# A two-layer model kernel on 8 cores: constant bf16 products on TensorE while it waits

**Trace summary.** The page is one execution under the profiler, slowest core; times in us unless marked ns, Lnnn a source line. Parts: engine busy times, 40 slices in busy tenths (PEclk is TensorE's granted clock), DMA queues, the critical chain, the costliest instruction groups (busy, mean ns, idle before and its releaser), DMA issues. The chain is left out here.

```text
span 732.4 us, 9755 instructions; the slowest of 8 cores (721.5 to 732.4 us)
## 1 busy us (share of the span) xinstructions
PE 607.3 (83%) x3518; PEld 534.5 (73%) x3518; DVE 430.6 (59%) x995; ACT 358.5 (49%) x905; POOL 75.4 (10%) x86
## 2 busy tenths in 40 slices
PE   5578998898978974967958898899789887875997
PEld 4458897887867973856847887788778786774876
DVE  2386647747746332122286697979797968573331
ACT  2374784685493353131265446646564755442410
POOL 0112022013004002000000400130012001200000
PEclk9799999999998797989887896999699978987999
DMA  7830300300000000700258111031001000102200
GB/s 170 260 102 1 101 1 30 102 0 30 2 1 30 1 1 1 212 1 0 36 115 238 22 44 36 1 102 58 16 0 44 2 1 7 37 1 75 90 1 14
DMA packets 40235, 36.33 MB, mean 50 GB/s; under 512 B 15305, under 2 KB 30492, under 8 KB 40188
## 3 DMA queue, kind: packets, MB, share of 16 engines
q1 hardware_dynamic: 40188, 35.72, 17.8%
HBM read 35.45 MB, written 0.26 MB: 49 GB/s over the span
## 5 line engine op out<-in xcount | busy, mean ns | idle before, releaser
L2578 DVE SCALAR_TENSOR_TENSOR s_act_in<-psum,s_conv_all,s_act_in 128x255 f32<-128x255 f32 (+2 forms) x192 | 79.2, 477 | 10.7 <-ACT s_act_in L2374 10.3
L1168 DVE SCALAR_TENSOR_TENSOR d_qkv<-d_pre,d_conv_all,d_qkv 128x256 f32<-128x256 f32 x144 | 62.2, 494 | 18.0 <-ACT d_qkv L1027 17.4
L2210 PE MATMUL psum<-s_sq,s_lefts 128*128 128x128 f32 x224 | 43.8, 356 | 14.8 <-DVE s_sq L2689 14.6
L2210 PEld LDWEIGHTS psum<-s_sq,s_lefts 128*128 128x128 f32 x224 | 38.9, 252 | 18.6 <-issue 13.5
L1212 DVE COPY_PREDICATED d_X<-square_mats,psum 128x256 f32<-128x256 uint32 x40 | 19.6, 500 | 27.8 <-PE psum L884 21.1
L2143 PE MATMUL psum<-s_pairs_level,s_uj 128*128 128x128 f32 x224 | 31.4, 281 | 4.6 <-DVE psum L2639 2.4
L2399 ACT ACTIVATE s_uj<-psum 128x512 f32<-128x512 f32 x28 | 16.8, 600 | 34.8 <-PE psum L2111 34.4
L2143 PEld LDWEIGHTS psum<-s_pairs_level,s_uj 128*128 128x128 f32 x224 | 28.4, 194 | 6.5 <-ACT s_uj L2399 3.3
L2374 ACT ACTIVATE s_act_in<-psum,s_conv_all 128x256 f32<-128x256 f32 x64 | 25.0, 483 | 15.5 <-PE psum L2094 15.5
L1057 ACT ACTIVATE d_y<-psum 128x256 f32<-128x256 f32 x48 | 18.0, 382 | 28.9 <-PE psum L861 25.6
L2824 POOL TENSOR_TENSOR s_own_pairs<-s_pairs,square_mats 128x1024 f32<-128x1024 f32 x4 | 9.7, 2432 | 210.0 <-DVE s_left_end L2620 210.0
(11 more groups left out here) (372 smaller groups left out, 1521.6 us busy)
## 6 DMA issues: line engine op xcount, KB each, us to landing
ahead<-L_ffn_routed_w SPq DMA_DIRECT2D x2, 1408.0 KB, 12.7
h_w_in<-L_attn_wq SPq DMA_DIRECT2D x4, 512.0 KB, 4.2
h_w_in<-L_attn_wk SPq DMA_DIRECT2D x4, 512.0 KB, 6.2
h_w_in<-L_attn_wv SPq DMA_DIRECT2D x4, 512.0 KB, 7.2
h_w_o<-L_attn_wo SPq DMA_DIRECT2D x4, 512.0 KB, 3.5
h_w_in<-L_attn_Wk SPq DMA_DIRECT2D x4, 512.0 KB, 5.0
h_w_in<-L_attn_Ww SPq DMA_DIRECT2D x4, 512.0 KB, 5.5
h_w_in<-L_attn_Wq SPq DMA_DIRECT2D x4, 512.0 KB, 3.7
```

Of the source, the lines that this page charges most:

```text
L1168: nc.vector.scalar_tensor_tensor(to, pre[:, w, h, at:at + T], conv_all[:, w, tap, m * HG + h:m * HG + h + 1], to, ALU.mult, ALU.add).then_ ...
L2210: last = nc.tensor.matmul(bank_of(r, 5 - l % 2), lefts[:, l, r, :], right_pair(aT[:, half * HG, :], r % 2 * P, BANK_KIND, l), start=True, ...
L2578: nc.vector.scalar_tensor_tensor(to, x, conv_all[:, min(w, V), m * HG + h, tap:tap + 1], to, ALU.mult, ALU.add).then_inc(conv_step, 1)
```

**Starting point.**

| | before |
|---|---|
| time, median of 3 runs (lowest to highest) | 744.0 us (738.2 to 754.58) |
| span of the profiled execution, slowest core (5) | 732.4 us |
| spans of the 8 cores in it | 721.5 to 732.4 us |
| mean granted TensorE clock, core 5 | 0.904 |
| mean granted clock by die | 0.913 and 0.916 |
| busy of core 5: TensorE products / weight loads | 607.3 us (83%) / 534.5 us (73%) |
| busy of core 5: VectorE / ScalarE / GpSimd | 430.6 us (59%) / 358.5 us (49%) / 75.4 us (10%) |

**Reference program.**

```python
# layer 0, attention: 16 heads of 128, delta rule over the 256 tokens
h = rmsnorm(x, ln1_w)
q, k, v = (silu(causal_conv4(h @ w)) for w in (wq, wk, wv))   # q, k: l2-normed per head
S = S * exp(g_t); S = S + beta_t * k_t (x) (v_t - k_t S); o_t = q_t S
x1 = x + (rmsnorm(o) * silu(h @ wga @ wgb)) @ wo
h2 = rmsnorm(x1, ln2_w)
x = layernorm(x + x1 + (silu(h2 @ w_gate) * (h2 @ w_up)) @ w_down)
# layer 0, second feed-forward: int8 weights with a scale for each output column
x = layernorm(x + ((silu((x @ w_gate8) * s_gate) * ((x @ w_up8) * s_up)) @ w_down8) * s_down)
# layer 1, attention: 16 heads, 128 slots each, gated
q, k, v, w = (silu(conv4(x @ W)) for W in (Wq, Wk, Wv, Ww))   # w: l2-normed per head
Sk = Sk * g_t + k_t (x) bw_t;  Sv = Sv * g_t + bw_t (x) v_t
o_t = softmax(q_t Sk * scale) Sv
x = layernorm(x + (rmsnorm(o) * norm_w * sigmoid(gate)) @ Wo)
# layer 1, feed-forward: 2 shared and top 4 of 16 routed experts of width 176
x = layernorm(x + moe(x))
```

**Modification.** A bf16 tile of ones is set once by GpSimd. `keep_busy` issues products of it (128x128 weights, 512 moving columns) into a PSUM bank that nothing reads at that point. Calls stand in TensorE's stream at the places below; in one place the wait for `pairs_ready` also moves ahead of the transposes of the output. All arithmetic of the result stays. Some 190 of these products run in all.

```diff
--- before.py
+++ after.py
@@ -64,6 +64,13 @@
     return np.ascontiguousarray(squares), np.ascontiguousarray(same_blocks), expert.view(np.int32)
 
 
+def keep_busy(c, bank, count):
+
+    for _ in range(count):
+        c.nc.tensor.matmul(c.psum[:, bank, :], c.filler[:, :], c.filler[:, :].unsqueeze(1).broadcast_to([P, 4, P]),
+                           start=True, stop=True)
+
+
 def view(v, at, *dims):
     return bass.AP(v.tensor, v.offset + at, [v.ap[0]] + [list(d) for d in dims])
 
@@ -104,6 +111,8 @@
         self.ahead = self.sb("ahead", [P, AHEAD])
         self.norm_cols = self.sb("norm_cols", [P, 2, KD])
         self.psum = ctx.enter_context(nc.psum_tensor("psum", [P, 8, 512], F32))
+        self.filler = self.sb("filler", [P, P], BF16)
+        self.filler_set = nc.alloc_semaphore(name="filler_set")
         self.ident = self.squares[:, 0, :]
         self.upper = self.squares[:, 1, :]
         self.lower = self.squares[:, 2, :]
@@ -180,6 +189,10 @@
             dve.wait_ge(c.x_in, 16)
             nc.vector.tensor_copy(c.xs[:, :, :], c.x[:, :, :])
 
+        @block.gpsimd
+        def _(pool):
+            nc.gpsimd.memset(c.filler[:, :], 1.0).then_inc(c.filler_set, 1)
+
 
 class Narrow:
 
@@ -228,7 +241,7 @@
                      ).then_inc(self.out_loaded, 16)
 
 
-def norm_stage(c, name, rms, plus_x, weight, eps, to_out=False, start_loads=None, mirrored=False):
+def norm_stage(c, name, rms, plus_x, weight, eps, to_out=False, start_loads=None, mirrored=False, fill=(0, 0)):
 
 
 
@@ -340,8 +353,9 @@
                 if to_out:
                     return
                 pe.wait_ge(c.ident_in, 16)
+                pe.wait_ge(c.filler_set, 1)
                 for g in range(steps):
-
+                    keep_busy(c, 7, fill[0])
                     pe.wait_ge(normed_done, step_tiles * (g + 1))
                     pe.wait_ge(stored, 3 * g)
                     for k in range(KD):
@@ -356,6 +370,7 @@
                                 last = nc.tensor.matmul(c.psum[:, KD + k, at:at + P], normed[:, j, k * P:(k + 1) * P],
                                                         c.mirror, start=True, stop=True)
                         last.then_inc(mirror_turned, 1)
+                    keep_busy(c, 7, fill[1])
 
             @block.gpsimd
             def _(pool):
@@ -822,6 +837,8 @@
                         project(V if n else Q, n + 1, 0)
 
                     pe.wait_ge(added, n + 1)
+                    if not ahead:
+                        keep_busy(c, 2, 10)
                     for half in range(2):
                         pe.wait_ge(XT_first, 2 * n + half + 1)
                         for i in range(half * HG, (half + 1) * HG):
@@ -917,6 +934,8 @@
                     for i in range(HG):
                         last = nc.tensor.matmul(bank_of(i, 6), chunk(Q, HG + i, n), state[:, i, :], start=True, stop=True)
                     last.then_inc(from_state_done, 1)
+                    if not ahead:
+                        keep_busy(c, 4, 3)
                     pe.wait_ge(rest_ready, n + 1)
                     pe.wait_ge(X_step, X_STEPS * n + X_STEPS)
                     for i in range(HG):
@@ -936,6 +955,8 @@
                                 last = nc.tensor.matmul(bank_of(unit, 1), o[:, unit, :], c.mirror, start=True, stop=True)
                         last.then_inc(o_turned, 1)
 
+                    if not ahead:
+                        keep_busy(c, 4, 4)
                     pe.wait_ge(o_normed, 2 * n + 1)
                     if ahead2:
                         pe.wait_ge(pre_ready, 3 * (n + 2) + Q + 1)
@@ -957,8 +978,12 @@
                         pe.wait_ge(pre_ready, 3 * (n + 2) + K + 1)
                     for half in range(2):
                         if half:
+                            if not ahead:
+                                keep_busy(c, 4, 9)
                             pe.wait_ge(o_normed, 2 * n + 2)
                             turn_output(1)
+                            if not ahead:
+                                keep_busy(c, 4, 3)
                             if ahead:
                                 pe.wait_ge(o_ready, 2 * n + 2)
                                 pe.wait_ge(o_gated, 2 * n + 2)
@@ -1399,6 +1426,7 @@
                                                     fused[:, f, j * P:(j + 1) * P], down_sb[:, f, :],
                                                     start=f == 0, stop=f == FT - 1)
                     last.then_inc(down_done, 1)
+                    keep_busy(c, 6, 5 if scales else 3)
 
             @block.scalar
             def _(act):
@@ -1635,12 +1663,14 @@
                                                c.ident[0:NE, 0:NE])
                 last.then_inc(cent_turned, 1)
                 nc.tensor.matmul(c.psum[:, BIAS_BANK, 0:NE], c.ones[0:1, :], bias_row, start=True, stop=True)
+                keep_busy(c, GATES_BANK, 6)
                 for j in range(NT):
                     pe.wait_ge(normed_done, j + 1)
                     for k in range(KD):
                         last = nc.tensor.transpose(c.psum[:, 0, (k * NT + j) * P:(k * NT + j + 1) * P],
                                                    c.x[:, j, k * P:(k + 1) * P], c.ident)
                 last.then_inc(turned, 1)
+                keep_busy(c, GATES_BANK, 2)
                 pe.wait_ge(hT_ready, 1)
                 pe.wait_ge(cent_ready, 1)
                 for n in range(NT):
@@ -2201,6 +2231,7 @@
                     for l in range(NL):
                         if l >= 2:
                             pe.wait_ge(mix_kept, NL * n + l - 1)
+                            keep_busy(c, 5 - l % 2, {2: 6, 3: 4}.get(l, 0) if ahead else {2: 4, 3: 2}.get(l, 1))
                         for half in range(2):
                             if l == 0:
                                 pe.wait_ge(aT_ready, 2 * n + half + 1)
@@ -2309,13 +2340,16 @@
                         products(n)
                     if m is not None:
                         turn_k(m)
+                        pe.wait_ge(pairs_ready, m + 1)
                     if n is not None:
+                        keep_busy(c, 2, 4)
                         turn_output(0, n)
                     if ahead:
-                        pe.wait_ge(pairs_ready, m + 1)
                         project(0, m + 1, (0,))
                     if n is not None:
-                        if m is not None:
+                        if m is None:
+                            keep_busy(c, 2, 4)
+                        else:
                             pe.wait_ge(bwT_ready, m + 1)
                         turn_output(1, n)
                     if ahead:
@@ -2324,7 +2358,10 @@
                         output(0, n)
                     if m is None:
                         output(1, n)
+                        keep_busy(c, 2, 3)
                         return
+                    if n is None:
+                        keep_busy(c, 5, 7)
                     pe.wait_ge(k_ready, m + 1)
                     if n is None:
                         pe.wait_ge(zeros_set, 1)
@@ -2343,8 +2380,11 @@
                 nc.tensor.transpose(c.psum[:, 0, 0:H], bias_rows[:, :], c.ident[0:H, 0:H]).then_inc(bias_turned, 1)
                 pe.wait_ge(bias_ready, 1)
                 project(3, 0)
+                pe.wait_ge(conv_step, convolved(0, 0))
+                keep_busy(c, 2, 11)
                 pe.wait_ge(conv_step, convolved(1, 0))
                 decay_logits(0)
+                keep_busy(c, 2, 18)
                 turn_w(0)
                 multiply_pairs(0)
                 turn_v(0)
@@ -2859,7 +2899,7 @@
             norm_stage(c, "n1", True, False, c.norm_cols[:, 0], 1e-6, start_loads=load_first, mirrored=True)
             delta_stage(c, io, heads, products, decays, gate_T, per_token)
         c.renew_sems()
-        norm_stage(c, "n2", True, False, c.norm_cols[:, 1], 1e-6)
+        norm_stage(c, "n2", True, False, c.norm_cols[:, 1], 1e-6, fill=(11, 4))
         c.moe_small = MoeSmall(c)
         c.w2_ahead = c.sb("w2_ahead", [P, W2_AHEAD, D])
         with ExitStack() as l1:
@@ -2885,9 +2925,9 @@
                 s_cols = c.sb("q_s_cols", [P, 2, DENSE_F], ctx=dense)
                 s_row = c.sb("q_s_row", [1, D], ctx=dense)
                 dense_stage(c, "mlp", w_mlp, (c.mlp_in, 48), cast=(w_q, q_words), start_loads=load_slots)
-                norm_stage(c, "n3", False, True, None, 1e-5)
+                norm_stage(c, "n3", False, True, None, 1e-5, fill=(12, 4))
                 dense_stage(c, "q", w_q, (c.q_cast, 3), (s_cols, s_row))
-            norm_stage(c, "n4", False, False, None, 1e-5, mirrored=True)
+            norm_stage(c, "n4", False, False, None, 1e-5, mirrored=True, fill=(10, 3))
             slots_stages(c, io, narrow, heads)
         c.renew_sems()
         with ExitStack() as moe:
```

**Outcome.** New time over old: 0.953, so faster.

| | before | after |
|---|---|---|
| time, median (lowest to highest), 6 runs each | 741.1 us (732.05 to 754.58) | 718.77 us (698.95 to 777.49) |
| ratio after / before | | 0.953, 95% interval 0.948 to 0.959 |
| span of core 5 in the profiled execution | 732.4 us | 690.1 us |
| mean granted clock of core 5 | 0.904 | 0.980 |

The account below looks back on a forecast made before the run. The prediction took TensorE, its granted clock down to half after waits, to bound much of the kernel where the change acts. 38 - 12 - 4 = 22 us, taken as 26, gave 744 - 26 = 718 us, range 703 to 733.

Parts of the forecast that it names:

- four windows: 10 us stretches with TensorE busy 9.88 to 10.00 us at clock 0.51 to 0.68: full clock saves 16 us together.
- the other dips: Starts of both dense stages, layer 1's first step and first products, tails, experts' start: estimated to save another 22 us.
- A third given back, 12 us: A third of the dips survive or are lost to VectorE and ScalarE limiting mixing levels and first step: 12 us less.
- Overruns, 4 us: Constant products outlasting their waits, in layer 1's first step and the small groups: 4 us charged.
- The bound of 0.30 us for a product: Most that one constant product takes at full clock, from two bf16 products over 512 columns in 0.60 us.
- Eighteen: Constant products in layer 1's first step: up to 5.4 us against a shorter wait.
- The sum: 38 - 12 - 4 = 22 us saved by bounds, taken as 26 us because constant products probably follow each other faster.
- The two deductions: 12 us for dips surviving or given back and 4 us for overruns, both taken from 38 us.
- The way to slower: Constant products don't hold the clock, 190 cost 100 us, a fifth beyond the waits: 764 us; slower had chance 0.04.

**Why the prediction came out right, and which of its terms missed.**

The main cause of the measured outcome: TensorE's granted clock no longer falls to half, because it multiplies through its waits, so its real products behind those waits run at 2.4 GHz instead of 1.2. The kernel went from 741.1 to 718.8 us, by a ratio of 0.953. The mean clock of core 5 rose from 0.904 to 0.980 and its span fell from 732.4 to 690.1 us. With the same 190 instructions at the same places but one moving column each, the clock was 0.914 to 0.917 and the shortest core span 722.3 us beside 722.9 us for the kernel before: no gain. With one group of ten in one wait of 2.8 us, the stretch behind it took 23.6 us on all eight cores, where it had taken 27.8 to 28.8 us; the whole kernel wasn't measurably faster by that one group (mean core span 725.7 us beside 726.2). The Trainium skill, TensorE: Matmul & The Clock Gate, What's actually happening, says that the default state is the throttled one and that activity lifts it. The traces agree: with 512-column products in the waits the clock is 1.00 in four windows of 10 us where it was 0.51 to 0.68, and with such products in the norms and dense stages alone, eleven that began at half clock (4.22 us instead of 2.53) had the full clock behind them.

Point by point:

- **What bounds the kernel.** The prediction read four windows with TensorE busy nearly throughout at a clock of 0.51 to 0.68 and took the missing clock as time to be had, 16 us, and 22 us for the other dips, 38 us in all. The last attention step of layer 0 and the mixings of layer 1's first three steps saved 5.2 + 4.3 + 4.8 + 4.0 = 18.3 us on core 5, everything else 24, 42 in all. The reading was right and the sizes near.
- **A third given back, 12 us.** This term missed. It assumed that a third of the dips survive, or that VectorE and ScalarE limit the mixing levels and layer 1's first step once TensorE is fast. On core 5 the mixing went from about 25 to 20.6 us in each of three steps, and the first step's two stretches saved 1.3 + 2.5 us. The reason is in the trace of before: from 452 to 456 us VectorE was busy 0.16 of 4 us while TensorE was busy throughout at clock 0.50 (columns: busy us and instructions of TensorE, its weight loads, VectorE, ScalarE, GpSimd, then the clock).

  ```profile
452.00:456.00 4.00, 4.00 (x20) 4.00 (x20) 0.16 (x1) 0.65 (x1) 0.00 (x0) 0.50 0.00 0
  ```

  VectorE ended the waits that brought the dip, but it didn't limit the products behind them. Some dips do survive: on core 5 one in the first step (clock 0.92 and 0.91 in two windows of 10 us), and in 5 of the 24 mixings of the eight cores, which took 21.9 to 23.2 us, 1.3 to 2.6 us more than the others. Together that is 9.6 us of the some 104 us that the dips of these 24 mixings had cost, under a tenth and not a third.
- **Overruns, 4 us.** This term missed too: on core 5 the measured cost is about zero. The norms behind the dense stages took 11.5 and 11.6 us as before (11.6 and 11.7). The bound of 0.30 us for a product came from two products with their full length; in a row they follow at 0.215 us, the figure of 215.7 ns that the Trainium skill (TensorE: Matmul & The Clock Gate, Wait — 56ns, not 53.3ns?) has for 512 columns at full clock, which this trace bears out. Eighteen took 4.05 us, not 5.4, where the wait had been 4.78 us, and 0.90 us of wait was left. That holds at full clock: with the products of the norms and dense stages alone, the eleven of the first norm started at half clock, took 4.22 us and put the norm's transposes back by 1.5 us.
- **The sum.** 26 us were forecast; the ratio of 0.953 gives 35 us, and core 5 alone 42 us. The two deductions were too large together by about the difference. That the time of 718 us agrees with the median of 718.8 us is luck: the six times of the changed kernel lie between 699 and 777 us, and the two shortest are 699.0 and 699.2 us. The direction and the mechanism were right, the gain was sized too small.
- **The way to slower.** It supposed that the products don't hold the clock and cost 0.53 us each. They hold it; where they ran at half clock they followed each other at 0.43 us. What they cost when there are too many was measured with doubled counts: 190 more added 22.6 us, 0.12 us each, since part of them fell into waits and the mixing absorbed its own.

That the parts are separate was measured: the mixing's 30 products alone saved 10.3 us, the norms' and dense stages' 52 alone 9.0, the other 108 alone 17.6, together 36.9 of 37.8 us. Not quite separate is the mixing: with its products alone 14 of 24 mixings kept a short dip (22.2 instead of 20.6 us, for one), with all products 5 of 24. Not tried was the moved wait by itself, but the run with one column for each product contains it and shows no effect.

**What to carry to other kernels.**

Where TensorE is busy at a low granted clock, take (1 - clock) x busy time as time to be had, and look at which wait came before the dip; the engine that ended the wait need not limit what follows. Constant products put into that wait cost nothing as long as they end before it does, so size each group by the idle time in the timeline and the spacing of products in a row (0.215 us for 512 bf16 columns here, 0.43 us where the group itself starts at half clock, which made eleven of them overrun a norm by 1.5 us). Prefer fewer where the wait ends on a chain that can't absorb a delay: doubling cost the norms most of it and the mixing none. The same instructions with one moving column each gave nothing here. Look at all cores: a group that closed a dip on one core left it on another.

**What the runs showed of the hardware.**

- The clock fell also where TensorE wasn't idle for long: waits of 2.22 and 2.06 us with 1.3 us of products between them ended in 0.50 for some 12 us on core 5 (first line below), though TensorE was busy from the second wait on.
- 190 weight loads of 128x128 bf16 with one column each left the clock where it was without them (0.914 to 0.917).
- A dip can last much longer than the wait ahead of it: after one wait of 2.77 us, TensorE ran 13 us at clock 0.50 while always busy (233 to 246 us of the kernel before, second line), and ten products of 2.33 us in all prevented it.
- The same groups in the same places held the clock on one core and not on another: of 24 mixings in one execution, five had a dip (0.50 for 3 us in one of them).
- Besides 0.50 and 1.00 there is a granted clock of 0.81, with 512 moving columns in the constant products and with one: core 2 of the changed kernel had it from 60 to 140 us (third line), when core 5 had 1.00, and core 0 of the kernel with one column had it in windows of 2 us from 60 to 134 us.

```profile
516.00:528.00 12.00, 9.94 (x48) 9.65 (x47) 7.27 (x18) 6.57 (x7) 0.00 (x0) 0.50 0.00 1
...
233.00:246.00 13.00, 13.00 (x60) 12.31 (x59) 4.35 (x5) 3.50 (x8) 2.65 (x7) 0.50 0.00 1
...
60.00:140.00 80.00, 77.27 (x428) 68.85 (x427) 44.34 (x98) 46.07 (x118) 10.41 (x17) 0.81 0.10 30
```
